# Moving the core-parity branch behind the opening of a layer-norm, WKV and mixture kernel

## The chip, the cores and the metric

The kernel runs on all eight cores of one Trainium2 chip. Each core has its own TensorE (PE), VectorE (DVE), ScalarE (ACT), GpSimd (POOL) and SyncE (SP), each with an instruction stream of its own, and 16 DMA engines. The time is the device time of the slowest core, in microseconds (us). Even cores (0, 2, 4, 6) and odd cores (1, 3, 5, 7) run different programs, so the slowest kind sets the result.

## The reference

The input `x` has 4 sequences of 4096 tokens with 1024 features, in float32. Everything starts from one layer normalization.

```
xn  = layernorm(x)
k, v, r = xn Wk^T, xn Wv^T, sigmoid(xn Wr^T)
kv  = k * v
wkv[t] = state[t] + exp(time_first) * kv[t]
state[t+1] = exp(-exp(time_decay)) * state[t] + kv[t]
s   = (r * wkv) Wo^T
g   = silu(sum over 8 chosen adapters of weight * (W xn + b))
y   = x + s * g
```

The scan over tokens is a recurrence within one sequence. The eight adapters of the second part are summed into one 1024 by 1024 matrix, since the sum over adapters can be taken of the weights.

## The kernel before

A pair of cores has one sequence. The even core computes tokens 0 to 2559, five chunks of 512 tokens (`FIRST`, line 102). The odd core computes tokens 2560 to 4095, three main chunks; because the recurrence needs a state, it first runs five warm chunks over tokens 0 to 2559, in which it needs only k, v and the scan, no r (`SECOND`, line 104). So an odd core runs 64 k and 64 v products of 8 matmuls and 24 r products, an even core 40 of each, and both then have the output products.

A chunk is four tiles of 128 tokens (`TPC`). A tile of rows is loaded by SP, `stats` on DVE takes mean and variance (line 334), `scale_and_shift` on POOL turns them into a scale and a shift with three small instructions (line 533), `normalize` on ACT writes the bf16 tile `xn` (line 437), eight transposes on PE bring it into a PSUM bank (line 231), and DVE or ACT copies it into `xnt`, the moving side of the products. The program of each engine is written out by hand with semaphores, and every engine executes in its own order.

The **opening** is what comes ahead of the loop over chunks. On PE it is 16 spin matmuls on zeroes, then for each of four tiles the transposes and 3 spin matmuls (lines 263 to 269). On DVE it is a memset that releases PE, the statistics of four tiles, their copies and small constants (lines 347 to 374). On ACT it is two exponentials, four normalizations, half of the last copy and one more exponential (lines 449 to 459). On POOL it is a memset, a wait for the second tile of rows, `load_w(0)`, four times `scale_and_shift` (lines 560 to 565); after that come `load_w(1)` to `load_w(7)`, a wait for the end of PE's opening, the first two mixture loads, and the loop.

`load_w(eb)` loads and converts one block of the k, v and r weights from float32 to bf16 on a queue that POOL issues to. An odd core loads only the k and v part (1 MB of float32) and the r parts later (`wr_at`); an even core loads all three parts (1.5 MB). Tiles 4 to 8 have row buffers of their own; SP issues the load of tile t when weight block t - 2 has landed (line 515), so the weight loads pace the next rows.

Parity decides which program an engine runs: `either` (line 589) reads the core's number, takes it modulo 2 and compares. The odd program is in the `If`, the even one in the `Else` behind it. PE, DVE and POOL call it first of all, ACT behind its two small loads, SP behind the loads of the first four tiles. `xnt_slot` says which of the five `xnt` buffers a chunk uses: buffer 0 for chunk 0 of an even core, 3 for chunk 0 of an odd core.

Of the kernel before, what the change touches and what calls it, by code (L numbers as in the profile page):

```python
# [10 lines left out]
AF = mybir.ActivationFunctionType  # L11
ALU = mybir.AluOpType
# [3 lines left out]
P = 128  # L16
# [19 lines left out]
class Half:  # L36
# [17 lines left out]
    def xnt_slot(self, c):  # L54
        return c - self.n_warm if c >= self.n_warm else self.n_main + c % 2

# [52 lines left out]
def build_program():  # L109
# [58 lines left out]
    q_x = [sem(f"q_x{i}") for i in range(N_ROWS)]  # L168
    q_w = [sem(f"q_w{i}") for i in range(NB)]
    q_wr = [sem(f"q_wr{i}") for i in range(2)]  # L170
    q_wo = [sem(f"q_wo{i}") for i in range(2)]
# [46 lines left out]
    def transposed(half, t, lo=0, hi=NB):  # L218
# [3 lines left out]
                [:, lo:hi, tb * P:(tb + 1) * P])  # L222

    def tensor_program(e, half):
        def spin(count):
            for _ in range(count):
                mm = e.matmul(pk[0][:], wst[0][:, 0:P], wst[0][:, 0:CH],
                              start=True, stop=True)
            return mm

        def transposes(t, bank, upper):
            e.wait_ge(a_norm, t + 1)
            if t > TPC:
                e.wait_ge(a_xnt, t - TPC)
            for db in range(NB):
                to = bank if db < NB // 2 else upper
                tr = e.transpose(to[:, db * P:(db + 1) * P],  # L237
                                 xn[t % 2][:, db * P:(db + 1) * P], s_ident[:])
            tr.then_inc(t_tr, 1)

        def product(bank, weights, base, moving):
# [20 lines left out]

        e.wait_ge(v_warm, 1)
        spin(16)
        e.wait_ge(q_ident, 16)
        for t in range(TPC):
            transposes(t, head_bank[t], head_bank[t] if t < TPC - 1 else last_head_bank)
            mm = spin(3)
        mm.then_inc(t_warm, 1)
        for c in range(half.n_chunk):  # L270
            m = c - half.n_warm
            rows = xnt[half.xnt_slot(c)]
            if c:
                e.wait_ge(a_xnt, TPC * c)
            else:
                e.wait_ge(a_head, 1)
                e.wait_ge(v_xnt, TPC)
            for eb in range(NB):
                n = NB * c + eb
                if c == 0:  # L280
                    e.wait_ge(q_w[eb], 16)
# [12 lines left out]
                t = tile_at(n, half.tiles())  # L294
                if t is not None:
                    transposes(t, pt, pt)
                if n in half.mix_at:
                    mix(half.mix_at[n])
# [16 lines left out]
        for gi, (kind, m, ob) in enumerate(half.rest):  # L315
            if gi >= 2:
                e.wait_ge(a_silu, gi - 1)
            for db in range(NB):
                mm = e.matmul(pk[gi % 2][:],  # L319
                              w_m[:, db * D + ob * P: db * D + (ob + 1) * P],  # L320
                              xnt[m][:, db * CH:(db + 1) * CH],
                              start=(db == 0), stop=(db == NB - 1))
# [9 lines left out]

    def vector_program(e, half):
        def stats(t):
            e.wait_ge(q_x[half.rows_at(t)], 16 * half.rows_use(t))
            if t >= 2:
                e.wait_ge(v_mv, t - 1)
            for h in range(2):
                e.bn_stats(s_st[t % 2][:, 6 * h:6 * (h + 1)],  # L339
                           row_buf[half.rows_at(t)][:, h * CH:(h + 1) * CH]  # L340
                           ).then_inc(v_stat, 1)
            e.wait_ge(v_stat, 2 * t + 2)
            if t >= 2:
                e.wait_ge(g_nmr, t - 1)
            e.bn_aggr(s_mv[t % 2][:], s_st[t % 2][:]).then_inc(v_mv, 1)  # L345

        e.memset(wst[0][:, 0:CH], 0.0).then_inc(v_warm, 1)
        e.memset(carry[:], 0.0).then_inc(v_zero, 1)
        for t in range(TPC):
            stats(t)  # L350
        for t in range(TPC):
            e.wait_ge(t_tr, t + 1)
            first, bank = (0, head_bank[t]) if t < TPC - 1 else (NB // 2, last_head_bank)
            e.tensor_copy(transposed(half, t, first),
                          bank.rearrange("p (d t) -> p d t", t=P)[:, first:NB]
                          ).then_inc(v_xnt, 1)
# [16 lines left out]
        e.wait_ge(a_consts, 2)  # L373
        e.wait_ge(v_zero, 1)
        for c in range(half.n_chunk):
            m = c - half.n_warm
            for eb in range(NB):
# [35 lines left out]
                if t is not None:  # L413
                    stats(t)
        e.wait_ge(v_outr, NB * half.n_main)
        e.wait_ge(v_carry, NB * half.n_chunk)
        si = len(half.ahead)
        for gi, (kind, m, ob) in enumerate(half.rest):
# [7 lines left out]
            else:  # L426
# [7 lines left out]
                            in1=xt_sb[gi % 6], op=ALU.add).then_inc(v_y, 1)  # L434

    def scalar_program(e, half):
        def normalize(t):
            e.wait_ge(g_nmr, t + 1)
            if t >= 2:
                e.wait_ge(t_tr, t - 1)  # L440
            e.activation(xn[t % 2][:], row_buf[half.rows_at(t)], AF.Identity,  # L441
                         bias=s_nmr[t % 2][:], scale=s_rstd[t % 2][:]).then_inc(a_norm, 1)

        def keep_transposed(t):
# [3 lines left out]

        e.wait_ge(q_cst, 16)
        e.activation(s_expd[:], s_cst[:, C_TDEC:C_TDEC + 8], AF.Exp).then_inc(a_expd, 1)  # L450
        e.activation(s_eu[:], s_cst[:, C_TFIR:C_TFIR + 8], AF.Exp).then_inc(a_consts, 1)
        for t in range(TPC):
            normalize(t)
        e.wait_ge(t_tr, TPC)
        e.copy(transposed(half, TPC - 1, 0, NB // 2),
               head_bank[TPC - 1].rearrange("p (d t) -> p d t", t=P)[:, 0:NB // 2]
               ).then_inc(a_head, 1)
        e.wait_ge(v_neg, 1)
        e.activation(s_dec[:], s_expd[:], AF.Exp).then_inc(a_consts, 1)
        for c in range(half.n_chunk):  # L460
            m = c - half.n_warm
            for eb in range(NB):
# [15 lines left out]
                if t is not None:  # L478
                    normalize(t)
                if n in half.mix_at:  # L480
# [24 lines left out]
    def sync_program(e, half):  # L505
# [23 lines left out]
        for i in range(4):  # L529
            e.wait_ge(q_out[i], 16 * len(half.rest) // 4)  # L530

    def gpsimd_program(e, half):
        def scale_and_shift(t):
            e.wait_ge(v_mv, t + 1)
            if t >= 2:
                e.wait_ge(a_norm, t - 1)
                e.wait_ge(g_nmr, t - 1)
            e.tensor_scalar(out=s_vep[t % 2][:], in0=s_mv[t % 2][:, 1:2], scalar1=EPS,  # L538
                            scalar2=1.0, op0=ALU.add, op1=ALU.mult).then_inc(g_vep, 1)
            e.wait_ge(g_vep, t + 1)  # L540
            e.tensor_tensor(out=s_rstd[t % 2][:], in0=s_vep[t % 2][:], in1=s_half[:],  # L541
                            op=ALU.pow).then_inc(g_rstd, 1)
            e.wait_ge(g_rstd, t + 1)
            e.tensor_scalar(out=s_nmr[t % 2][:], in0=s_mv[t % 2][:, 0:1],  # L544
                            scalar1=s_rstd[t % 2][:], scalar2=-1.0,
                            op0=ALU.mult, op1=ALU.mult).then_inc(g_nmr, 1)

        def load_mix(u):
# [15 lines left out]
        for t in range(TPC):  # L564
            scale_and_shift(t)
        for eb in range(1, NB):
# [4 lines left out]
        for n in range(NB * half.n_chunk + len(half.ahead)):  # L571
            t = tile_at(n + half.lead, half.tiles())
            if t is not None:
                scale_and_shift(t)
            if n in half.wr_at:
# [19 lines left out]
    with nc.Block() as block:  # L595
        @block.tensor
        def _(e):
            either(e, tensor_program)

        @block.vector  # L600
        def _(e):
            either(e, vector_program)

        @block.scalar
        def _(e):
            e.dma_start(out=s_cst[:], in_=d_cst).then_inc(q_cst, 16)
            e.dma_start(out=s_ident[:], in_=d_identb).then_inc(q_ident, 16)
            either(e, scalar_program)

# [6 lines left out]
        @block.gpsimd  # L616
        def _(e):
            either(e, gpsimd_program)

# [62 lines left out]
```

## Time and profile before

| | us |
|---|---|
| median of 3 runs | 411.35 |
| lowest and highest of them | 410.87, 452.77 |
| the profiled execution's own time | 411.76 |
| its span, core 5, the slowest | 410.0 |
| spans of the odd cores | 408.0 to 410.0 |
| spans of the even cores | 398.1 to 399.7 |

The profiled execution is another execution than the three timed ones. Its time is 1.76 us more than the span of its slowest core, which is what lies around the span. On core 5 PE is busy for 385.0 us (94%), DVE 254.7 us (62%), ACT 146.5 us (36%) and POOL 65.8 us (16%). The rows below give starts and durations in us from the start of the span; a name such as `outr` in a load of rows is the memory that serves as row buffer early on.

### The profile page before, as it was taken

Reading aid. Unit: us, or ns where it says so; the run is one execution under the profiler, and the core shown is the slowest. Engines: PE = TensorE matmul, PEld = TensorE weight load, DVE = VectorE, ACT = ScalarE, POOL = GpSimd, SP = SyncE. Lnnn points to the kernel's source line nnn. Section 1 sums busy time; section 2 is a strip of 40 time slices with the busy share of each in tenths; the row PEclk is TensorE's granted clock in tenths of the full one; section 3 lists DMA queues with packets and bytes.
Section 4 is the critical chain, followed back from the end, with each engine's and each line's share of the span. In section 5 each row is a group of like instructions: output and inputs, shape, how many; then the busy total and the mean of one; then the engine's idle time right before and its main releaser. Section 6 shows DMA issues by size and latency. Waiting matters only on the chain.

```text
span 410.0 us, 6559 instructions; the slowest of 8 cores (398.1 to 410.0 us)
## 1 busy us (share of the span) xinstructions
PE 385.0 (94%) x2012; PEld 176.2 (43%) x2012; DVE 254.7 (62%) x426; ACT 146.5 (36%) x195; POOL 65.8 (16%) x129
## 2 busy tenths in 40 slices
PE   4698967999999999999999999999999999999993
PEld 1343423444444444444444444444444444444441
DVE  2653738886786786787777787756666544333332
ACT  1520543545445445445433444332222322222220
POOL 0711312222222233222111112210000000000000
PEclk9898989999999999999999999999999999999999
DMA  6499996227366598957617606987500154445421
GB/s 195 86 190 203 220 199 201 62 94 155 90 169 153 109 210 173 217 166 159 150 53 135 124 0 111 181 225 153 103 2 1 39 163 137 154 154 159 146 77 58
DMA packets 16649, 55.11 MB, mean 134 GB/s; under 512 B 2016, under 2 KB 2016, under 8 KB 14304
## 3 DMA queue, kind: packets, MB, share of 16 engines
q0 software_dynamic: 4800, 25.17, 34.9%
q1 hardware_dynamic: 11520, 29.37, 22.2%
q8 instruction: 18, 0.29, 0.3%
q10 hardware_dynamic: 288, 0.10, 0.1%
q14 instruction: 23, 0.19, 0.1%
HBM read 73.50 MB, written 6.29 MB: 195 GB/s over the span
## 4 chain that ended last, share of the span: by engine, by line
PE 82%; DMA 12%; POOL 2%; issue 1%; DVE 1%; ACT 0%; SPq 0%; POOLq 0%; DVEq 0%; ACTq 0%
PE pv L243 33%; PE pk L243 24%; PE pk L319 10%; PE pr L243 10%; DMA w_kvr<-w 6%; DMA xbuf<-x 4%; PE pt L237 3%; PE pm L256 2%; DMA outr<-x 2%; POOL w_kvr L557 1%; POOL s_rstd L541 1%; POOL s_nmr L544 0%; DVE s_st L339 0%; ACT xn L441 0%; POOL s_vep L538 0%
## 5 line engine op out<-in xcount | busy, mean ns | idle before, releaser
L243 PE MATMUL pv<-xnt,w_kvr 128*128 128x512 bf16 x512 | 124.5, 387 | 4.7 <-DVE kv_sb L385 4.7
L243 PE MATMUL pk<-xnt,w_kvr 128*128 128x512 bf16 x512 | 121.5, 380 | 1.7 <-ACT xnt L446 1.4
L392 DVE TENSOR_TENSOR_SCAN y_sb<-s_dec,carry,kv_sb 128x512 f32<-128x512 f32 x64 | 82.3, 1285 | 5.5 <-DVE kv_sb L385 0.5
L243 PEld LDWEIGHTS pv<-xnt,w_kvr 128*128 128x128 bf16 x512 | 50.6, 99 | 67.9 <-issue 10.1
L385 DVE TENSOR_TENSOR kv_sb<-k_sb,pv 128x512 f32<-128x512 f32 x64 | 44.0, 688 | 49.7 <-PE pv L243 48.1
L243 PEld LDWEIGHTS pk<-xnt,w_kvr 128*128 128x128 bf16 x512 | 47.7, 98 | 60.0 <-issue 10.4
L467 ACT COPY k_sb<-pk 128x512 f32<-128x512 f32 x64 | 37.5, 585 | 58.3 <-PE pk L243 58.3
L319 PE MATMUL pk<-xnt,w_m 128*128 128x512 bf16 x192 | 45.4, 379 | 0.0
L243 PE MATMUL pv<-outr,w_o 128*128 128x512 bf16 x192 | 45.4, 379 | 0.0
L243 PE MATMUL pr<-xnt,w_kvr 128*128 128x512 bf16 x192 | 45.4, 379 | 0.0
L493 ACT ACTIVATE k_sb<-pk,s_bias 128x512 f32<-128x512 f32 x24 | 16.5, 689 | 62.4 <-PE pk L319 62.4
L472 ACT ACTIVATE r_sb<-pr 128x512 bf16<-128x512 f32 x24 | 14.4, 598 | 65.8 <-PE pr L243 65.8
L446 ACT COPY xnt<-pt 128x1024 bf16<-128x1024 bf16 x28 | 28.3, 1012 | 26.3 <-PE pt L237 26.3
L538 POOL TENSOR_SCALAR s_vep<-s_mv 128x1 f32<-128x1 f32 x32 | 6.0, 187 | 175.0 <-DVE s_mv L345 174.6
L339 DVE BATCH_NORM_STATS2 s_st<-outr 128x6 f32<-128x512 f32 x40 | 25.7, 685 | 11.3 <-DMA outr<-x 11.1
L441 ACT ACTIVATE xn<-outr,s_nmr,s_rstd 128x1024 bf16<-128x1024 f32 x20 | 24.8, 1241 | 17.1 <-POOL s_nmr L544 17.1
L319 PEld LDWEIGHTS pk<-xnt,w_m 128*128 128x128 bf16 x192 | 18.8, 98 | 22.6
L243 PEld LDWEIGHTS pv<-outr,w_o 128*128 128x128 bf16 x192 | 18.8, 98 | 22.6
L243 PEld LDWEIGHTS pr<-xnt,w_kvr 128*128 128x128 bf16 x192 | 18.8, 98 | 22.6
L544 POOL TENSOR_SCALAR s_nmr<-s_mv,s_rstd 128x1 f32<-128x1 f32 x32 | 24.9, 779 | 5.6 <-POOL s_rstd L541 5.6
L237 PE MATMUL pt<-s_ident,xn 128*128 128x128 bf16 x232 | 17.8, 220 | 5.7 <-ACT xn L441 5.7
L429 DVE TENSOR_TENSOR y_sb<-k_sb,pv 128x512 f32<-128x512 f32 x12 | 8.3, 688 | 22.8 <-PE pv L243 22.8
(49 smaller groups left out, 209.1 us busy)
## 6 DMA issues: line engine op xcount, KB each, us to landing
wst<-wsel POOLq DMA_DIRECT2D x16, 1024.0 KB, 9.3
outr<-x SPq DMA_DIRECT2D x20, 512.0 KB, 8.5
xbuf<-x SPq DMA_DIRECT2D x12, 512.0 KB, 6.6
xbuf<-xt SPq DMA_DIRECT2D x24, 256.0 KB, 3.2
w_kvr<-w POOLq DMA_DIRECT2D x8, 512.0 KB, 12.1
yt<-kv_sb SPq DMA_DIRECT2D x12, 256.0 KB, 2.2
yt<-y_sb SPq DMA_DIRECT2D x12, 256.0 KB, 2.3
w_kvr<-w POOLq DMA_DIRECT2D x2, 1024.0 KB, 17.5
```

Source lines behind the costliest of these rows:

```text
L237: tr = e.transpose(to[:, db * P:(db + 1) * P], xn[t % 2][:, db * P:(db + 1) * P], s_ident[:])
L243: mm = e.matmul(bank[:], weights[:, base + db * P: base + (db + 1) * P], moving[:, db * CH:(db + 1) * CH], start=(db == 0), stop=(db == NB ...
L319: mm = e.matmul(pk[gi % 2][:], w_m[:, db * D + ob * P: db * D + (ob + 1) * P], xnt[m][:, db * CH:(db + 1) * CH], start=(db == 0), stop=(db ...
L339: e.bn_stats(s_st[t % 2][:, 6 * h:6 * (h + 1)], row_buf[half.rows_at(t)][:, h * CH:(h + 1) * CH]).then_inc(v_stat, 1)
L385: e.tensor_tensor(out=kv_sb[n % 2][:], in0=k_sb[n % 2][:], in1=pv[n % 2][:], op=ALU.mult).then_inc(v_kv, 1)
L392: e.tensor_tensor_scan(out=y_sb[n % 2][:, 1:1 + CH], data0=s_dec[:, eb:eb + 1].broadcast_to((P, CH)), data1=kv_sb[n % 2][:], initial=carry ...
L441: e.activation(xn[t % 2][:], row_buf[half.rows_at(t)], AF.Identity, bias=s_nmr[t % 2][:], scale=s_rstd[t % 2][:]).then_inc(a_norm, 1)
L446: e.copy(transposed(half, t), pt[:].rearrange("p (d t) -> p d t", t=P)).then_inc(a_xnt, 1)
L467: e.copy(k_sb[n % 2][:], pk[n % 2][:]).then_inc(a_k, 1)
L472: e.activation(r_sb[n % 2][:], pr[n % 2][:], AF.Sigmoid).then_inc(a_r, 1)
L493: e.activation(k_sb[gi % 2][:], pk[gi % 2][:], AF.Silu, bias=s_bias[:, ob:ob + 1]).then_inc(a_silu, 1)
L544: e.tensor_scalar(out=s_nmr[t % 2][:], in0=s_mv[t % 2][:, 0:1], scalar1=s_rstd[t % 2][:], scalar2=-1.0, op0=ALU.mult, op1=ALU.mult).then_i ...
```

## The change

The opening of PE, DVE, ACT and POOL becomes a function of its own (`tensor_opening`, `vector_opening`, `scalar_opening`, `gpsimd_opening`) that both kinds of cores run, and each of these engines calls `either` behind it. SP stays as it was. To make the opening the same for both kinds:

- chunk 0 of an even core now uses `xnt` buffer 3, and its later chunks count on from there modulo 5;
- POOL's opening loads the k and v part of weight block 0 on every core. An even core loads the r part of block 0 as its first step behind the branch, with a semaphore `q_r0`, on which PE waits ahead of its first r product;
- the second program of an odd core is otherwise as it was.

The core of the diff, of the calls and of POOL:

```
     def xnt_slot(self, c):
-        return c - self.n_warm if c >= self.n_warm else self.n_main + c % 2
+        if c >= self.n_warm:
+            return (c - self.n_warm + 3 * (not self.n_warm)) % MAX_MAIN
+        return self.n_main + c % 2
...
+    def tensor_opening(e):
+        e.wait_ge(v_warm, 1)
+        spin(e, 16)
+        e.wait_ge(q_ident, 16)
+        for t in range(TPC):
+            transposes(e, t, head_bank[t], head_bank[t] if t < TPC - 1 else last_head_bank)
+            mm = spin(e, 3)
+        mm.then_inc(t_warm, 1)
...
                 if m >= 0:
                     if half.wr_at and m == 0 and eb % 4 == 0:
                         e.wait_ge(q_wr[eb // 4], 16)
+                    if not half.wr_at and n == 0:
+                        e.wait_ge(q_r0, 16)
...
+    def gpsimd_opening(e):
+        e.memset(s_half[:], -0.5).then_inc(g_half, 1)
+        e.wait_ge(g_half, 1)
+        e.wait_ge(q_x[1], 16)
+        e.dma_start(out=w_kvr[:, 0:2 * D], in_=d_w[0, :, 0:2 * D]).then_inc(q_w[0], 16)
+        for t in range(TPC):
+            scale_and_shift(e, t)
+
     def gpsimd_program(e, half):
...
-        e.memset(s_half[:], -0.5).then_inc(g_half, 1)
-        e.wait_ge(g_half, 1)
-        e.wait_ge(q_x[1], 16)
-        load_w(0)
-        for t in range(TPC):
-            scale_and_shift(t)
+        if not half.wr_at:
+            e.dma_start(out=w_kvr[:, 2 * D:W_EB], in_=d_w[0, :, 2 * D:W_EB]).then_inc(q_r0, 16)
         for eb in range(1, NB):
             load_w(eb)
         e.wait_ge(t_warm, 1)
...
         @block.tensor
         def _(e):
+            tensor_opening(e)
             either(e, tensor_program)
 
         @block.vector
         def _(e):
+            vector_opening(e)
             either(e, vector_program)
 
         @block.scalar
         def _(e):
             e.dma_start(out=s_cst[:], in_=d_cst).then_inc(q_cst, 16)
             e.dma_start(out=s_ident[:], in_=d_identb).then_inc(q_ident, 16)
+            scalar_opening(e)
             either(e, scalar_program)
...
         @block.gpsimd
         def _(e):
+            gpsimd_opening(e)
             either(e, gpsimd_program)
```

## Rows read from the trace of the kernel before

**Rows 1.** Spans and mean granted TensorE clock of three of the cores.

```profile
core 0: 399.7 us, clock 1.000
core 3: 408.1 us, clock 0.993
core 5: 410.0 us, clock 0.983
```

**Rows 2.** Chain of waits of core 5, first 75 us: start, duration, what.

```profile
19.93 23.37 DMA w_kvr<-w
...
43.36 18.45 DMA xbuf<-x
...
61.97 1.30 DVE s_st L339 x2
```

**Rows 3.** Timeline of core 5: start, duration, instruction, idle time before and releaser.

```profile
3.87 0.10 POOL L560 MEMSET s_half<- 128x1 f32 x1 [3.18 <-issue]
...
6.94 1.29 DVE L339 BATCH_NORM_STATS2 s_st<-outr 128x6 f32<-128x512 f32 x2 [2.40 <-DMA outr<-x]
...
10.71 0.66 POOL L557 DMA_DIRECT2D w_kvr<-w  x1 [6.74 <-DMA outr<-x]
...
17.23 3.80 POOL L557 DMA_DIRECT2D w_kvr<-w  x7 [0.17 <-issue]
...
21.14 1.89 PE L243 MATMUL pk<-xnt,w_kvr 128*128 128x512 bf16 x8 [0.39 <-ACT xnt L455]
...
39.38 3.49 PE L243 MATMUL pv<-xnt,w_kvr 128*128 128x512 bf16 x8 [1.86 <-DVE kv_sb L385]
```

**Rows 4.** Stretches of core 5: length, busy per engine, clock, DMA share, GB/s.

```profile
16.00:18.00 2.00, 2.00 (x13) 1.16 (x11) 0.69 (x1) 1.83 (x2) 1.57 (x4) 0.50 0.00 0
21.00:68.00 47.00, 38.54 (x185) 17.07 (x186) 25.00 (x48) 14.97 (x19) 8.92 (x18) 0.90 0.98 208
68.00:300.00 232.00, 232.00 (x1283) 107.46 (x1281) 172.57 (x287) 100.55 (x134) 48.17 (x87) 1.00 0.61 134
```

**Rows 5.** Line 590, the branch, core 5: durations in ns, start in us.

```profile
L590 POOLq TENSOR_LOAD <-partition_id_ptr x1: 853/853/853, 1.0 to 1.0; - x1
L590 PEldq TENSOR_LOAD <-partition_id_ptr x1: 1900/1900/1900, 1.2 to 1.2; - x1
L590 POOLq TENSOR_LOAD <-partition_id x1: 1717/1717/1717, 1.9 to 1.9; - x1
L590 ACTq TENSOR_LOAD <-partition_id_ptr x1: 2867/2867/2867, 2.0 to 2.0; - x1
L590 PEldq TENSOR_LOAD <-partition_id x1: 2126/2126/2126, 3.1 to 3.1; - x1
L590 POOLq ALU_OP  x1: 59/59/59, 3.7 to 3.7; - x1
L590 ACTq TENSOR_LOAD <-partition_id x1: 2777/2777/2777, 4.9 to 4.9; - x1
L590 SPq TENSOR_LOAD <-partition_id x1: 637/637/637, 7.6 to 7.6; - x1
```

**Rows 6.** The same issue of weight blocks 1 to 7 in the timeline of core 3.

```profile
15.32 3.80 POOL L557 DMA_DIRECT2D w_kvr<-w  x7 [0.17 <-issue]
```

**Rows 7.** Timeline of core 0, an even core: the same columns.

```profile
10.17 0.10 POOL L560 MEMSET s_half<- 128x1 f32 x1 [9.48 <-issue]
...
12.38 1.28 ACT L450 ACT_TABLE_LOAD   x1 [12.38 <-issue]
...
20.73 3.80 POOL L557 DMA_DIRECT2D w_kvr<-w  x7 [0.17 <-issue]
...
24.11 1.89 PE L243 MATMUL pk<-xnt,w_kvr 128*128 128x512 bf16 x8 [0.39 <-ACT xnt L455]
```

**Rows 8.** Line 590 on core 0: the compares of PE and ACT.

```profile
L590 PEldq COMPARE_BRANCH  x1: 5918/5918/5918, 6.8 to 6.8; - x1
L590 ACTq COMPARE_BRANCH  x1: 50/50/50, 8.1 to 8.1; - x1
```

More of the change, by code:

```diff
@@ L169, in build_program @@
     q_w = [sem(f"q_w{i}") for i in range(NB)]
+    q_r0 = sem("q_r0")
     q_wr = [sem(f"q_wr{i}") for i in range(2)]
@@ L222, in transposed, with spin, transposes @@
                 [:, lo:hi, tb * P:(tb + 1) * P])
-    def tensor_program(e, half):
[L225 to L239, printed above, removed]
+    def spin(e, count):
+        for _ in range(count):
+            mm = e.matmul(pk[0][:], wst[0][:, 0:P], wst[0][:, 0:CH],
+                          start=True, stop=True)
+        return mm
+    def transposes(e, t, bank, upper):
+        e.wait_ge(a_norm, t + 1)
+        if t > TPC:
+            e.wait_ge(a_xnt, t - TPC)
+        for db in range(NB):
+            to = bank if db < NB // 2 else upper
+            tr = e.transpose(to[:, db * P:(db + 1) * P],
+                             xn[t % 2][:, db * P:(db + 1) * P], s_ident[:])
+        tr.then_inc(t_tr, 1)
+    def tensor_opening(e):
[6 more added lines that the diff above has]
+        mm.then_inc(t_warm, 1)
+    def tensor_program(e, half):
         def product(bank, weights, base, moving):
@@ L261, in mix @@
             mm.then_inc(t_mix, 1)
-        e.wait_ge(v_warm, 1)
-        spin(16)
-        e.wait_ge(q_ident, 16)
-        for t in range(TPC):
-            transposes(t, head_bank[t], head_bank[t] if t < TPC - 1 else last_head_bank)
-            mm = spin(3)
-        mm.then_inc(t_warm, 1)
         for c in range(half.n_chunk):
@@ L295, in tensor_program @@
                 if t is not None:
-                    transposes(t, pt, pt)
+                    transposes(e, t, pt, pt)
                 if n in half.mix_at:
@@ L320, in tensor_program @@
                               w_m[:, db * D + ob * P: db * D + (ob + 1) * P],
-                              xnt[m][:, db * CH:(db + 1) * CH],
+                              xnt[half.xnt_slot(half.n_warm + m)]
+                              [:, db * CH:(db + 1) * CH],
                               start=(db == 0), stop=(db == NB - 1))
@@ L331, in tensor_program, with stats, vector_opening @@
                 si += 1
[L333 to L345, printed above, removed]
+    def stats(e, half, t):
+        e.wait_ge(q_x[half.rows_at(t)], 16 * half.rows_use(t))
+        if t >= 2:
+            e.wait_ge(v_mv, t - 1)
+        for h in range(2):
+            e.bn_stats(s_st[t % 2][:, 6 * h:6 * (h + 1)],
+                       row_buf[half.rows_at(t)][:, h * CH:(h + 1) * CH]
+                       ).then_inc(v_stat, 1)
+        e.wait_ge(v_stat, 2 * t + 2)
+        if t >= 2:
+            e.wait_ge(g_nmr, t - 1)
+        e.bn_aggr(s_mv[t % 2][:], s_st[t % 2][:]).then_inc(v_mv, 1)
+    def vector_opening(e):
         e.memset(wst[0][:, 0:CH], 0.0).then_inc(v_warm, 1)
@@ L349, in vector_program @@
         for t in range(TPC):
-            stats(t)
+            stats(e, FIRST, t)
         for t in range(TPC):
@@ L353, in vector_program @@
             first, bank = (0, head_bank[t]) if t < TPC - 1 else (NB // 2, last_head_bank)
-            e.tensor_copy(transposed(half, t, first),
+            e.tensor_copy(transposed(FIRST, t, first),
                           bank.rearrange("p (d t) -> p d t", t=P)[:, first:NB]
@@ L374, in vector_program @@
         e.wait_ge(v_zero, 1)
+    def vector_program(e, half):
         for c in range(half.n_chunk):
@@ L413, in vector_program @@
                 if t is not None:
-                    stats(t)
+                    stats(e, half, t)
         e.wait_ge(v_outr, NB * half.n_main)
@@ L434, in vector_program, with normalize, scalar_opening @@
                             in1=xt_sb[gi % 6], op=ALU.add).then_inc(v_y, 1)
-    def scalar_program(e, half):
[L437 to L442, printed above, removed]
+    def normalize(e, half, t):
+        e.wait_ge(g_nmr, t + 1)
+        if t >= 2:
+            e.wait_ge(t_tr, t - 1)
+        e.activation(xn[t % 2][:], row_buf[half.rows_at(t)], AF.Identity,
+                     bias=s_nmr[t % 2][:], scale=s_rstd[t % 2][:]).then_inc(a_norm, 1)
+    def scalar_opening(e):
+        e.wait_ge(q_cst, 16)
+        e.activation(s_expd[:], s_cst[:, C_TDEC:C_TDEC + 8], AF.Exp).then_inc(a_expd, 1)
+        e.activation(s_eu[:], s_cst[:, C_TFIR:C_TFIR + 8], AF.Exp).then_inc(a_consts, 1)
+        for t in range(TPC):
+            normalize(e, FIRST, t)
+        e.wait_ge(t_tr, TPC)
+        e.copy(transposed(FIRST, TPC - 1, 0, NB // 2),
+               head_bank[TPC - 1].rearrange("p (d t) -> p d t", t=P)[:, 0:NB // 2]
+               ).then_inc(a_head, 1)
+        e.wait_ge(v_neg, 1)
+        e.activation(s_dec[:], s_expd[:], AF.Exp).then_inc(a_consts, 1)
+    def scalar_program(e, half):
         def keep_transposed(t):
@@ L447, in keep_transposed @@
                    pt[:].rearrange("p (d t) -> p d t", t=P)).then_inc(a_xnt, 1)
[L449 to L459, printed above, removed]
         for c in range(half.n_chunk):
@@ L478, in scalar_program @@
                 if t is not None:
-                    normalize(t)
+                    normalize(e, half, t)
                 if n in half.mix_at:
@@ L530, in sync_program, with scale_and_shift @@
             e.wait_ge(q_out[i], 16 * len(half.rest) // 4)
-    def gpsimd_program(e, half):
[L533 to L546, printed above, removed]
+    def scale_and_shift(e, t):
+        e.wait_ge(v_mv, t + 1)
+        if t >= 2:
+            e.wait_ge(a_norm, t - 1)
+            e.wait_ge(g_nmr, t - 1)
+        e.tensor_scalar(out=s_vep[t % 2][:], in0=s_mv[t % 2][:, 1:2], scalar1=EPS,
+                        scalar2=1.0, op0=ALU.add, op1=ALU.mult).then_inc(g_vep, 1)
+        e.wait_ge(g_vep, t + 1)
+        e.tensor_tensor(out=s_rstd[t % 2][:], in0=s_vep[t % 2][:], in1=s_half[:],
+                        op=ALU.pow).then_inc(g_rstd, 1)
+        e.wait_ge(g_rstd, t + 1)
+        e.tensor_scalar(out=s_nmr[t % 2][:], in0=s_mv[t % 2][:, 0:1],
+                        scalar1=s_rstd[t % 2][:], scalar2=-1.0,
+                        op0=ALU.mult, op1=ALU.mult).then_inc(g_nmr, 1)
+    def gpsimd_opening(e):
[3 more added lines that the diff above has]
+        e.dma_start(out=w_kvr[:, 0:2 * D], in_=d_w[0, :, 0:2 * D]).then_inc(q_w[0], 16)
+        for t in range(TPC):
+            scale_and_shift(e, t)
+    def gpsimd_program(e, half):
         def load_mix(u):
@@ L573, in gpsimd_program @@
             if t is not None:
-                scale_and_shift(t)
+                scale_and_shift(e, t)
             if n in half.wr_at:
```

1 line of the change is left out of this document (removed).

## The prediction

> **What bounds the kernel now.** I read the spans of the cores first. The odd core 5 ends 10.3 us after the even core 0 (410.0 against 399.7) [rows 1], so only what the change does to odd cores counts, until it costs even cores about 12 us. The stretches of core 5 come next. From 68 to 300 us PE is busy for all of its 232.00 us; from 21 to 68 us it is busy for 38.54 of 47.00 us while the DMA share is 0.98 [rows 4]. So there are two phases: a first one paced by transfers, with 8.46 us of idle PE in it, and a second one that is pure PE work and ends later by as much as it starts later. The chain of waits says what the first phase hangs on: weight transfers from 19.93 to 43.30, then the load of one tile of rows from 43.36 to 61.81, then its statistics [rows 2]; the transposes and products follow. The head of that chain is POOL's issue of weight blocks 1 to 7 at 17.23 [rows 3], and from 16 to 18 us the DMA share is 0.00 [rows 4]: the DMA engines stand idle and wait for this very issue.
>
> A second core confirms it. Core 3 issues the same seven loads at 15.32, 1.91 us ahead of core 5 [rows 3, 6], and its span is 1.9 us shorter [rows 1]. I take a delay of this issue to be worth its full length at the end.
>
> **Odd cores, ahead of the opening.** The branch leaves the front of POOL, DVE, PE and ACT. On core 5 POOL's first own instruction then moves from 3.87 to about 1.1. Nothing follows from it: POOL waits for the second tile of rows until 10.71 and DVE sits idle for 2.40 us before the first tile, which arrives at 6.94 [rows 3]. SP issued those rows before its own branch and still does. The gain is 0. PE's spin starts and ends earlier and its idle time before the first transposes grows. The cost I take as 0, because POOL's four scale-and-shifts run on rows and statistics and need only the normalizations of two tiles before, not the pace of the transposes; if that cover were gone, the opening's matmuls would run at the lower of the two clocks, which is granted anyway from 16 to 18 us (0.50) [rows 4].
>
> **Odd cores, behind the opening: POOL.** This is the term that counts. Between the last scale-and-shift, ending at 17.07, and the issue at 17.23 there now stand two dependent register loads of the core's number, a modulo and a compare. On core 5 today they are 0.853 + 1.717 + 0.059 us, and from the first load's start at 1.0 to POOL's memset at 3.87 it is 2.85 us [rows 3, 5]. The price depends on the traffic. Loads that started while rows were just being issued took longer: 1.717 on POOL, 2.867 + 2.777 on ACT. The first one on POOL, before any traffic, took 0.853, and SP's second one, at 7.6 us, took 0.637 [rows 5]. At 17 us the core's own DMA engines are idle [rows 4], so the nearest rows are the quick ones: 0.853 + 0.637 = 1.49, with modulo, compare and gaps of 0.2 about 1.7. Other cores are in their openings at the same time and may have their first weight block in flight, so I go slightly up, to **2.0 us**. The ends that I keep are 1.5 us and 5.8 us (ACT's two loads, 5.64, with the modulo and compare). The odd arm lies directly behind the compare, and the memset of 3.87 starts about 0.1 us behind the modulo at 3.7, so no fetch is added.
>
> The Trainium skill prices such a load lower: "Runtime: NRT & Kernel Launch", Instruction fetch mechanics, has about 200 ns per register. Three registers are loaded here, which as an estimate by that page would make the term 0.6 us, some 0.8 with the rest, and the sum 412.2. No row of line 590 comes near it, so the rows stand.
>
> Queued behind POOL's branch are the seven weight loads, the first two mixture loads and all later POOL work; SP's loads of tiles 4 to 8 wait for weight blocks and move with them. Nothing is late in their place: the DMA queue itself was the wait.
>
> **Odd cores: PE, DVE, ACT.** PE's opening ends at about 20.7 and its sequencer meets the branch a little earlier. Its two loads cost 1.900 + 2.126 = 4.03 us at the front [rows 5]; now they run beside weight traffic, so I take 4 us and keep 1.3 to 5.6. The first product moves from 21.14 [rows 3] to about 25. The pause may drop the clock: behind a 1.86 us pause eight products took 3.49 us instead of 1.89 [rows 3], 1.6 us more. Together 5.6 us late, against 8.46 us of idle PE in this phase plus the 2.0 us by which the transfers move. Cost 0; without that cover it would be up to 5.6 - 2.0 = 3.6 us. DVE's and ACT's branches fall into the time before the first k product can be copied out, which itself comes 4 us later: 0.
>
> **Even cores.** They lose a late start (POOL's memset at 10.17 instead of 3.87, 6.3 us of fetching the far arm [rows 3, 7]) and get the fetch back behind the opening. POOL: opening done at 17.07 as on core 5, branch 2.0, fetch 4.2 (ACT: compare at 8.15, next instruction at 12.38) to 6.3, the r part of block 0 0.66: blocks 1 to 7 at 24.1 to 26.2, against 20.73 [rows 7, 8], 3.4 to 5.5 us later. PE: 20.7 + 4.0 + 5.92 (its compare with the fetch in it [rows 8]) = 30.7 against 24.11, 6.6 us later. Even unabsorbed, that is a span of 399.7 + 6.6 = 406.3, under the odd 412.0. Worth 0 in the metric.
>
> **Sum.** The profiled execution took 411.76, of which 410.0 is span. 411.76 + 0 + 2.0 + 0 + 0 = 413.8. The median of the timed runs, 411.35, stands 0.41 lower, so the forecast for the new median is **413.4 us**, 0.5% slower. That is within 2%, about what a measurement of this kernel can tell from no change.
>
> **The rivals.** *A, the delay is swallowed or the read is nearly free.* The weight stream would have slack, or the cores would spread out and disturb each other less, or the reads would go at the quickest row, 2 x 0.637. Against it: the DMA share of 0.00 just before the issue and the pair of cores 3 and 5. Time 411.4 to 412.6, around 412.1; the figure that the page "Runtime: NRT & Kernel Launch" gives for a register load leads here too. Chance 0.18.
>
> *B, the register loads are as slow as ACT's.* Other cores' traffic decides, not the core's own. POOL then needs 5.8 us: 411.35 + 5.8 = 417.2, or with PE's lag not covered somewhere from 415 up. For it: POOL, PE and ACT each needed 1.7 us or more for their second load [rows 5]. Chance 0.13.
>
> *C, the other side of 2%: the far jump of the even cores in a full DMA queue.* Today the fetch takes place beside 2 MB of rows. In the new place PE's fetch comes when weight and row loads hold all 16 engines, and a load of rows took 18.45 us to land there [rows 2]. If an instruction block waited as long, PE's first product on an even core would be at 20.7 + 4.0 + 18.45 = 43.2, 19.1 us later, and the time 399.7 + 19.1 + 1.76 = 420.6. It decides from about 12.3 us of delay on. Against it: POOL's weight loads wait for POOL's own fetch, until 24.1 to 26.2, so PE's fetch, from 24.7, starts about level with them and not behind a full queue. The Trainium skill has the mechanism ("Runtime: NRT & Kernel Launch", Instruction fetch mechanics: a taken branch to outside the fetched window stalls on a DMA fetch), and the 6.3 us of POOL agree. Chance 0.04.
>
> *D, faster by over 2%.* It would need 8.2 us off the odd cores, whose opening waits for rows and not for the branch. Chance 0.01.
>
> **How the numbers follow.** Forecast case (POOL 1.5 to 3.5 us late, 412.8 to 414.9) 0.64, A 0.18, B 0.13, C 0.04, D 0.01. Faster 0.01; slower by over 2%, above 419.6, is C and a tail of B, 0.04; the rest, 0.95, is within 2%. The range takes in the forecast, A and most of B: 410.8 to 417.2.
>
> **What would show it.** On odd cores the two register loads of POOL at about 17 us, 1.5 to 2.0 us together, the seven weight loads issued at 19.2, the statistics of the last buffered tile (61.97) at 64, PE without idle time from about 70 and the same work behind it. PE's first product at about 25, its idle time before 68 us smaller. On even cores DVE and PE active from about 2 us, the weight loads at 24 to 26. The forecast is wrong if an odd core issues its weight loads as early as now, if its end does not move with that issue, or if an even core becomes the slowest.

## Result and profile after

The changed kernel takes 412.7 us (median of 16 runs, 411.32 to 413.35) against 411.2 us for the kernel before (16 runs, 410.27 to 452.77). The ratio is 1.0033, 95% interval 1.0021 to 1.0045: about 1.4 us slower, within the 2% that count as no change. Timed once more on another chip, beside later experiments, it gave 412.26 against 411.83, ratio 1.0007, interval 0.9990 to 1.0025. The two intervals together leave the loss between nothing and 0.45%. Runs in which one die ran slow are left out of the ratios and of the means of spans below.

The profiled execution's span is 411.2 us. These are the spans of four cores, with their mean granted clock:

```profile
core 0: 402.6 us, clock 0.983
core 1: 411.2 us, clock 0.986
core 2: 404.1 us, clock 0.979
core 5: 411.1 us, clock 0.985
```

Odd cores still set the time; core 0 has gained no time by its early opening, it ends 2.9 us later than in [rows 1]. Core 5 answers to the rows of before best, since it was the slowest there. First its chain of waits, as in [rows 2]:

```profile
21.25 22.81 DMA w_kvr<-w
...
44.12 18.64 DMA xbuf<-x
...
62.93 1.30 DVE s_st L346 x2
```

Then its timeline, as in [rows 3]:

```profile
10.30 0.66 POOL L563 DMA_DIRECT2D w_kvr<-w  x1 [9.13 <-DMA outr<-x]
...
18.55 3.80 POOL L577 DMA_DIRECT2D w_kvr<-w  x7 [1.70 <-issue]
...
21.62 1.89 PE L255 MATMUL pk<-xnt,w_kvr 128*128 128x512 bf16 x8 [0.39 <-ACT xnt L460]
...
33.08 3.31 PE L255 MATMUL pk<-xnt,w_kvr 128*128 128x512 bf16 x8 [4.39 <-ACT k_sb L479]
```

The idle time ahead of weight blocks 1 to 7 has grown from 0.17 to 1.70 us: 1.53 us are the branch. The issue moved by 1.32 us (17.23 to 18.55), the statistics of tile 8 by 0.96 us and the end of core 5 by 1.1 us. Core 5 is one of four: on cores 1, 3 and 7 the branch costs the same, but the rows of the opening also land at other times than before. Their issue moved by 2.27, 1.25 and 3.12 us and their spans by +2.1, -1.3 and +1.7 us. On average over the four odd cores the issue came 2.0 us later (16.2 to 18.2) and the end 0.9 us later. The branch of core 5, line 606 now, durations in ns:

```profile
L606 POOLq TENSOR_LOAD <-partition_id_ptr x1: 849/849/849, 16.5 to 16.5; - x1
L606 POOLq TENSOR_LOAD <-partition_id x1: 457/457/457, 17.4 to 17.4; - x1
L606 PEldq TENSOR_LOAD <-partition_id_ptr x1: 1020/1020/1020, 18.5 to 18.5; - x1
L606 PEldq TENSOR_LOAD <-partition_id x1: 562/562/562, 19.6 to 19.6; - x1
L606 ACTq TENSOR_LOAD <-partition_id_ptr x1: 7764/7764/7764, 21.4 to 21.4; - x1
L606 DVEq TENSOR_LOAD <-partition_id_ptr x1: 6820/6820/6820, 22.4 to 22.4; - x1
L606 ACTq TENSOR_LOAD <-partition_id x1: 1610/1610/1610, 29.2 to 29.2; - x1
```

POOL and PE read the core's number in 1.3 and 1.6 us, before the weights are in flight; ACT and DVE start 3 to 4 us after POOL's issue, and their first read alone takes 7.8 and 6.8 us. ACT cannot copy a product out meanwhile, and PE waits 4.39 us for it at 33.08. Yet the end does not see this wait. Two stretches of core 5, as in [rows 4]:

```profile
21.00:68.00 47.00, 35.90 (x178) 15.91 (x176) 24.50 (x51) 16.10 (x20) 10.22 (x20) 0.96 1.01 210
70.00:300.00 230.00, 230.00 (x1274) 106.56 (x1273) 170.76 (x284) 98.33 (x132) 48.16 (x87) 1.00 0.61 135
```

PE is now idle for 11.10 us of this transfer-paced phase instead of 8.46 and never behind it.

One regularity carries all that follows. On core 5 the span less the start of the statistics of tile 8 is 410.0 - 61.97 = 348.0 before and 411.1 - 62.93 = 348.2 after. It is 348.0 to 349.4 on every odd core of every kernel below whose trace has the records of that tile, save e8, where something else decides. So an odd core's time is three terms: when POOL issues its weight blocks, how long it takes from there to tile 8 (the **stage**), and 348.1 us. The stage of core 5 was 44.7 us before and is 44.4 us after.

### The profile page after: what moved, and what is told of

It reads as the page before. It is cut to its first block, busy times and chain, and to the rows that moved or that the text cites. A ratio compares the mean times of both kernels' runs of the same rounds, so it can differ in the third digit from the quotient of the medians.

```text
span 411.2 us, 6559 instructions; the slowest of 8 cores (400.1 to 411.2 us)
## 1 busy us (share of the span) xinstructions
PE 382.3 (93%) x2012; PEld 175.0 (43%) x2012; DVE 254.8 (62%) x426; ACT 146.5 (36%) x195; POOL 65.8 (16%) x129
## 4 chain that ended last, share of the span: by engine, by line
PE 82%; DMA 12%; POOL 2%; issue 1%; DVE 1%; ACT 0%; POOLq 0%; SPq 0%; DVEq 0%; ACTq 0%
PE pv L255 33%; PE pk L255 24%; PE pk L326 10%; PE pr L255 10%; DMA w_kvr<-w 6%; DMA xbuf<-x 4%; PE pt L239 3%; DMA outr<-x 2%; PE pm L268 2%; POOL s_rstd L552 1%; POOL w_kvr L577 1%; POOL s_nmr L555 0%; DVE s_st L346 0%; ACT xn L450 0%; POOL s_vep L549 0%
## 5 line engine op out<-in xcount | busy, mean ns | idle before, releaser
L255 PE MATMUL pv<-xnt,w_kvr 128*128 128x512 bf16 x512 | 120.9, 379 | 5.1 <-DVE kv_sb L395 5.1
L395 DVE TENSOR_TENSOR kv_sb<-k_sb,pv 128x512 f32<-128x512 f32 x64 | 44.0, 687 | 55.8 <-PE pv L255 44.4
L239 PEld LDWEIGHTS pt<-s_ident,xn 128*128 128x128 bf16 x232 | 15.3, 99 | 19.7 <-issue 14.3
```

The source lines that it names most:

```text
L239: tr = e.transpose(to[:, db * P:(db + 1) * P], xn[t % 2][:, db * P:(db + 1) * P], s_ident[:])
L255: mm = e.matmul(bank[:], weights[:, base + db * P: base + (db + 1) * P], moving[:, db * CH:(db + 1) * CH], start=(db == 0), stop=(db == NB ...
L395: e.tensor_tensor(out=kv_sb[n % 2][:], in0=k_sb[n % 2][:], in1=pv[n % 2][:], op=ALU.mult).then_inc(v_kv, 1)
```

## Experiments

The expectations name three theories. **P**: the change costs what POOL's reads cost ahead of the weight blocks, and a delay of that issue counts in full. **Q**: it costs what the reads of ACT and DVE cost by stalling PE. **K**, formed after e2: even and odd cores slow each other's transfers down, so the length of the stage on an odd core depends on when even cores do theirs.

The table has for each kernel the ratio to the kernel before, and by how much the mean span of its odd and of its even cores differs from that of the kernel before on the same chip, in us. The two means behind such a difference make it uncertain by 0.3 to 0.7 us on odd cores.

| kernel | ratio (95%) | odd | even |
|---|---|---|---|
| e1 POOL's branch in front | 1.0052 (1.0027 to 1.0078) | -0.7 | +12.0 |
| e2 only POOL's behind | 0.9987 (0.9963 to 1.0010) | -1.5 | +7.8 |
| e3 POOL reads twice | 1.0074 (1.0048 to 1.0099) | +2.5 | +4.0 |
| e4 all read early | 1.0002 (0.9981 to 1.0022) | +0.2 | +1.0 |
| e5 before, even cores late | 0.9923 (0.9896 to 0.9950) | -2.8 | +5.7 |
| e6 before, block 1 early | 0.9956 (0.9937 to 0.9974) | -1.5 | -2.8 |
| e7 e4 with block 1 early | 0.9977 (0.9954 to 1.0000) | -1.6 | -2.6 |
| e8 arms exchanged | 1.0092 (1.0063 to 1.0121) | +4.3 | +1.0 |
| e9 e6 with even cores late | 0.9914 (0.9891 to 0.9937) | -3.5 | +0.9 |
| e10 e7 with even cores late | 0.9892 (0.9873 to 0.9911) | -4.9 | +3.5 |
| e11 the change again | 1.0007 (0.9990 to 1.0025) | +0.4 | +3.3 |
| e12 the change, even cores late | 0.9978 (0.9959 to 0.9997) | -1.5 | +8.2 |

### e1 and e2: one half of the change each

```
# e1, in the changed kernel
-            gpsimd_opening(e)
-            either(e, gpsimd_program)
+            def whole(e, half):
+                gpsimd_opening(e)
+                gpsimd_program(e, half)
+            either(e, whole)
# e2: the same for tensor, vector and scalar instead of gpsimd
```

> POOL takes its branch ahead of its opening again, PE, DVE and ACT keep theirs behind the opening. Theory P (the change costs what POOL's two reads of the core number cost ahead of weight blocks 1 to 7, 1.5 us): POOL issues these blocks at the old time, the ratio goes from 1.0033 back to 1.000, about 411.2 us. Theory Q (the reads of ACT and DVE, which took 9.4 and 8.0 us behind the opening, cost the time by stalling PE): the ratio stays at 1.003, about 412.6 us.

> The complement: only POOL takes its branch behind the opening; PE, DVE and ACT take theirs first, as in the kernel before. Theory P: the whole loss is there, ratio 1.003 to 1.004, about 412.6 us. Theory Q: ratio 1.000, about 411.2 us. Even cores should then be slower than in the kernel before, since their opening starts late and the weight blocks also pay the fetch of the far arm, but still under the odd cores.

By their ratios both go against P and are what Q says: e1 stays up (1.0052, with 1.003 inside its interval) and e2 is at 1.000 within its own. The cores tell another story, and neither theory had it. In e1, where PE, ACT and DVE have their reads behind the opening, Q wants slower odd cores. They were 0.7 us faster than before, though the first product came late (at 27.07 on core 3, against 18.34 before); the change repeated in e11 was 0.4 us slower, 1.1 us apart. That is P's side. But the even cores rose by 12 us and became the slowest, so the time went up instead of down. Line 606 on its core 2, an even one, and the first product there:

```profile
L606 PEldq TENSOR_LOAD <-partition_id_ptr x1: 7541/7541/7541, 21.4 to 21.4; - x1
...
L606 PEldq TENSOR_LOAD <-partition_id x1: 2487/2487/2487, 29.0 to 29.0; - x1
...
L606 PEldq COMPARE_BRANCH  x1: 6664/6664/6664, 31.7 to 31.7; - x1
```

```profile
38.72 3.57 PE L255 MATMUL pk<-xnt,w_kvr 128*128 128x512 bf16 x8 [15.60 <-issue]
```

POOL has no branch in its way here and fills the DMA queue first; PE's two reads then take 10.0 us and its jump 6.66 us, and the first product waits until 38.72. This is the mechanism of rival C, a far jump beside the weight loads, at work. In the change it came about in part: PE's jump took 7.3 to 7.6 us on cores 2 and 6, whose PE met it at about 24 us, and 3.5 to 3.6 us on cores 0 and 4, whose PE met it at 19, ahead of POOL's issue at 20.0 and 19.7.

In e2 odd cores issued their blocks as late as in the change (core 5 at 18.92) and yet ended 1.5 us earlier than before in the mean. Timeline and chain of its core 5:

```profile
18.92 3.80 POOL L577 DMA_DIRECT2D w_kvr<-w  x7 [1.88 <-issue]
```

```profile
21.62 20.07 DMA w_kvr<-w
...
41.75 17.80 DMA xbuf<-x
```

The stage is 59.70 - 18.92 = 40.8 us instead of 44.7; on cores 1 and 7 it is 41.9 and 42.4, against 43.9 and 44.7 before. What differs around it is the even cores: their POOL, late and with a slow read and jump, issued their weight blocks at 27.6 to 31.8, against 20.5 to 20.9 in the kernel before. That is where theory K came from; P as I had it, with the full length of any delay, falls.

The slow read itself deserves a look. On core 0, an even one, POOL's two loads, and the stretch in which they ran:

```profile
L606 POOLq TENSOR_LOAD <-partition_id_ptr x1: 4080/4080/4080, 20.3 to 20.3; - x1
L606 POOLq TENSOR_LOAD <-partition_id x1: 1983/1983/1983, 24.5 to 24.5; - x1
```

```profile
20.00:26.00 6.00, 5.56 (x50) 3.37 (x49) 3.50 (x16) 3.17 (x4) 0.48 (x2) 1.00 0.00 0
```

The core's own DMA engines moved nothing, and the reads took 6.1 us, while the odd cores moved 168 to 202 GB/s each. It is what rival B supposed, that other cores' traffic decides, though no run changes that traffic alone.

### e3 and e4: more of the read, and none of it

```
# e3
             gpsimd_opening(e)
+            e.partition_id() % 2
             either(e, gpsimd_program)
# e4, on PE, DVE, ACT and POOL
+            odd = e.partition_id() % 2 == 1
             gpsimd_opening(e)
-            either(e, gpsimd_program)
+            either(e, gpsimd_program, odd)
```

> The changed kernel with one more pair of reads of the core number on POOL ahead of its branch (result unused), 1.3 us by the changed kernel's rows. Theory P: a delay of this issue is worth its full length, so 1.3 us more than the changed kernel, ratio 1.0065, about 413.9 us. Theory Q: no more than the changed kernel, ratio 1.0033, about 412.6 us.

> All four engines read the core number and compute parity first of all; the compare and branch stay behind the opening. Theory P: POOL issues weight block 1 on an odd core about 1.4 us earlier than in the changed kernel, ratio 1.000, about 411.2 us; DVE and ACT have no stall of 8 to 9 us. Even cores keep their early opening and their fetch behind it. Theory P with a gain: if the read beside the first rows also holds back nothing, no more than 411.2. Rival: the compare and branch itself, not the reads, holds the issue back (the sequencer drains or refetches), ratio stays near 1.003.

In e3 the time moved as P said, in e4 POOL's wait did. In e3 that wait ahead of the blocks grew again, here on core 7:

```profile
20.47 3.80 POOL L577 DMA_DIRECT2D w_kvr<-w  x7 [3.14 <-issue]
```

From 1.70 to 3.14 us it is 1.44 us, and the ratio rose from 1.0033 or 1.0007 (the two timings of the change) to 1.0074, by 1.7 to 2.8 us. In e4 the wait ahead of the blocks on core 5 is 0.33 us, the compare takes 0.04 us, and the ratio is 1.0002. So in POOL's wait the read is the cost, and the compare and branch is not. Its issues come at 17.0 us in the mean over the odd cores, against 18.2 in the change and 16.2 before. In the time e4 lies below the change's first timing (1.0033) and cannot be told from the second (1.0007). Q is out: in e1 odd cores have the reads of ACT and DVE behind the opening and are faster than before, in e3 the time rises by a read on POOL alone, and in the change the 4.39 us that PE waits for ACT leave its end where POOL's issue puts it. e4 says nothing on Q, since it takes away both reads.

By the Trainium skill's price of a register load ("Runtime: NRT & Kernel Launch", Instruction fetch mechanics, about 200 ns per register) the three registers would take 0.6 us, as an estimate; the rows have 1.3 us on POOL with all cores' queues nearly quiet and 9.4 us for ACT beside the weights.

### e5: even cores late

```
# in the kernel before, POOL; s_idle and g_idle are declared above
             scale_and_shift(t)
+        if not half.wr_at:
+            for i in range(12):
+                e.tensor_tensor(out=s_idle[:], in0=s_vep[1][:], in1=s_half[:],
+                                op=ALU.pow).then_inc(g_idle, 1)
+                e.wait_ge(g_idle, i + 1)
         for eb in range(1, NB):
             load_w(eb)
```

> The kernel before, with one thing added on even cores alone: between POOL's opening and weight block 1 stand 12 dependent one-column powers, about 0.74 us each (0.56 and the gap of 0.18), 9 us together. Odd cores execute the same program as before. Theory K (the transfers of even and odd cores slow each other down, so what an odd core's weight stage takes depends on when the even cores start theirs): odd cores issue blocks 1 to 7 at the old times, but reach the statistics of tile 8 after about 41 us instead of 44.5, and end about 3 us earlier, near 406; even cores end about 408, time about 409.5. Theory P alone (each core's stage has its own pace): odd cores unchanged, 411.2 us.

K holds, and the kernel beats the one before and the changed one: 409.14 us against 412.04, ratio 0.9923, by doing nothing useful on four cores for 9 us. Odd cores run the very program of before and end 2.8 us earlier. Timeline of core 5:

```profile
16.66 3.80 POOL L559 DMA_DIRECT2D w_kvr<-w  x7 [0.17 <-issue]
...
57.49 1.29 DVE L341 BATCH_NORM_STATS2 s_st<-xbuf 128x6 f32<-128x512 f32 x2 [4.06 <-DMA xbuf<-x]
```

The stage is 40.8 us, and 41.9 and 42.3 us on cores 3 and 7, against 44.7, 44.8 and 44.7 before. The whole stage of core 5 in the kernel before, and then in e5:

```profile
17.23:61.97 44.74, 37.72 (x184) 17.08 (x182) 21.31 (x46) 15.28 (x19) 11.12 (x21) 0.88 0.98 192
```

```profile
16.66:57.49 40.83, 33.65 (x186) 15.51 (x187) 21.05 (x44) 15.25 (x19) 11.10 (x21) 1.00 1.00 206
```

The last two columns are the DMA share and GB/s. Over the stages that can be read, odd cores moved 8.4 to 8.8 MB each time, at 189 to 194 GB/s before and 202 to 207 in e5. Two shorter stretches of core 5, of the kernel before,

```profile
20.00:30.00 10.00, 9.61 (x47) 4.19 (x45) 5.27 (x18) 1.97 (x4) 2.10 (x4) 1.00 1.06 190
30.00:40.00 10.00, 8.14 (x34) 3.34 (x33) 3.46 (x7) 1.17 (x2) 0.87 (x3) 0.86 1.00 204
```

and the same of e5:

```profile
20.00:30.00 10.00, 10.00 (x48) 4.51 (x46) 4.61 (x9) 1.76 (x3) 1.51 (x3) 1.00 1.06 224
30.00:40.00 10.00, 8.21 (x44) 3.71 (x43) 5.59 (x10) 2.55 (x4) 1.74 (x4) 1.00 1.05 238
```

The same stretches of core 0, an even one, before and then in e5:

```profile
20.00:30.00 10.00, 9.42 (x61) 4.71 (x60) 5.63 (x19) 4.11 (x6) 5.25 (x11) 1.00 0.69 107
30.00:40.00 10.00, 9.50 (x45) 4.27 (x45) 5.87 (x12) 3.18 (x5) 0.00 (x0) 1.00 1.01 152
```

```profile
20.00:30.00 10.00, 8.90 (x57) 4.06 (x54) 4.80 (x18) 4.00 (x6) 7.54 (x16) 1.00 0.05 11
30.00:40.00 10.00, 1.83 (x5) 0.72 (x6) 1.75 (x4) 1.68 (x2) 4.77 (x9) 0.67 0.80 131
```

On core 5 the share is full in both kernels, 1.00 to 1.06, but the same 16 engines move 224 and 238 GB/s instead of 190 and 204. In the first stretch the even cores move 1 to 58 GB/s each in e5, against 107 to 116 before. In the second they are loading again (issues at 28.2 to 31.8), 103 to 147 against 152 to 166. Core 7 is an exception in the first stretch, 188 GB/s against 199. A short stretch can also hold another mix of weights and rows, so the proof is the whole stage and not these rates. A full DMA share does not say that a core's transfers are at their own limit. Where even and odd cores meet, in the memory or on the way to it, no run shows.

### e6 and e7: weight block 1 into the idle stretch

```
# e6, in the kernel before, POOL
         load_w(0)
+        load_w(1)
         for t in range(TPC):
             scale_and_shift(t)
-        for eb in range(1, NB):
+        for eb in range(2, NB):
             load_w(eb)
# e7: e4, with the k and v parts of blocks 0 and 1 in gpsimd_opening
```

> The kernel before, with weight block 1 issued right behind block 0, ahead of the four scale-and-shifts; blocks 2 to 7 follow where blocks 1 to 7 stood. It fills the stretch in which the DMA engines stood idle (share 0.00 from 16 to 18 us). Theory P: the stage is paced by the total of its transfers, of which one of seven weight blocks has moved into idle time, so odd cores end 2 to 3 us earlier, 408.5 us. Theory K: all cores do it, the idle time is common to all, so the same. Rival: the block delays the third and fourth tile of rows and POOL's own issue by 0.6 us, and the stage gains nothing, 411.2 us or more.

> The kernel with the reads of the core number first (e4) and the k and v parts of weight blocks 0 and 1 both in the shared opening; an even core loads both r parts behind its branch. By P: e4's time less 2 to 3 us, 408.5 us, as e6; even cores about 400. If it beats e6, the early opening of even cores is worth something by itself.

Right in kind, smaller in size: 0.9956 and 0.9977, 1.8 and 0.9 us, where 2 to 3 were expected. From 16 to 18 us the DMA share of core 5 in e6 is 0.79, with 158 GB/s, where it was 0.00 [rows 4]; the idle time has been used. e7 is not ahead of e6, so no gain of the shared opening by itself is seen, even with its read out of the way.

### e8: the far jump on odd cores

```
-        with e.If(e.partition_id() % 2 == 1):
-            program(e, SECOND)
-        with e.Else():
-            program(e, FIRST)
+        with e.If(e.partition_id() % 2 == 0):
+            program(e, FIRST)
+        with e.Else():
+            program(e, SECOND)
```

> The changed kernel with the two arms exchanged: the even program directly behind the compare, the odd one behind it, so that odd cores take the far jump. On even cores of the changed kernel POOL needed about 3.0 us from its compare to its next instruction, PE 3.6 us. Theory P: odd cores issue their weight blocks 3 us later still, at about 21.5, ratio 1.010, about 415.3 us, less by up to 1 us where theory K holds, since even cores then are ahead by 3 us. Rival: the price of the arm is small against transfers, 412.6 us.

Ratio 1.0092, 416.24 us, close to what P expected. Core 5, POOL and PE's first product:

```profile
22.01 3.80 POOL L577 DMA_DIRECT2D w_kvr<-w  x7 [5.30 <-issue]
```

```profile
33.47 3.57 PE L255 MATMUL pk<-xnt,w_kvr 128*128 128x512 bf16 x8 [12.84 <-issue]
```

5.30 less 1.70 makes the far arm 3.6 us longer than the near one for POOL. The first product comes 12 us later than in the change, and the span less the start of tile 8's statistics is 345.1 to 345.2 us on all four odd cores (413.9 less 68.82 on core 1): something other than this tile set the end. It is not the late first product alone, which on core 3 came at 23.79 already. What it is stays open, and with it the rule of the three terms for delays of this size.

### e9 to e12: together, and the change alone again

e9 is e6 and e10 is e7, each with 10 of the powers of e5 on even cores; e11 is the changed kernel; e12 is the changed kernel with the 12 powers of e5. In e10 and e12 the powers also stand ahead of the r parts of the even cores.

> The kernel before with both single changes that helped: weight block 1 ahead of the scale-and-shifts (e6) and even cores later, here by 10 powers, about 7.4 us (e5). By P and K together: odd cores end at 405 to 405.5 (e6's 407.1 less what e5 gained for odd cores), even cores at 397.3 + 7.4 = 404.7, time about 407.5, ratio 0.989. Rival: the two gains are one and the same (both fill or empty the same stretch), ratio 0.992 as e5.

> e7 (reads first, blocks 0 and 1 in the shared opening) with the even cores later by 10 powers. By P and K the same as e9, 407.5 us, ratio 0.989. If the shared opening is worth something in itself it is below e9.

> The changed kernel itself, beside e9, e10 and e12 on one chip, since its first timing was on another one. It should give 1.003 to 1.004 again.

> The changed kernel with its even cores later by the 12 powers of e5, about 9 us. Read on the odd cores alone. By K their stage loses about 2.5 us, as in e5, so they end at about 407.5, which is about 1.5 us (the two reads on POOL) above the odd cores of e5. Even cores, 402.6 + 9, may set the time at 411 to 413. Rival: with the even cores out of the way the reads cost nothing on odd cores, 406, as e5.

e10 is the best kernel found: 407.32 us against 411.83, ratio 0.9892. Chain of waits of its core 5:

```profile
19.32 18.34 DMA w_kvr<-w
37.72 18.40 DMA xbuf<-x
56.28 1.30 DVE s_st L348 x2
```

Against [rows 2] the weights, six blocks behind the issue and not seven, take 18.34 instead of 23.37 us, and tile 8 has its statistics 5.69 us earlier. e9 gave 408.58; the intervals of the two meet, so that e10 is ahead of e9 is likely and not shown. The even cores of e9 ended 0.9 us later than those of the kernel before, and those of e6 2.8 us earlier, so 7.4 us of idling cost them 3.7 us: they too have waits to absorb a delay.

e11 was expected at 1.003 to 1.004 and came out at 1.0007, its interval overlapping the first one's. e12 says best what the change costs an odd core once even cores are out of the way: odd cores 1.5 us faster than before, those of e5 2.8 us faster, each against the kernel before on its own chip and uncertain by 0.5 us. The difference, 1.2 us, is near the 1.53 us of POOL's branch. The even cores were expected to set the time at 411 to 413 us; they and the odd ones ended about level, at 410.6.

## Why the prediction came out right, and where it missed

The forecast was 413.4 us, 2.05 us up, in a range of 410.8 to 417.2; measured were 412.7 us and 1.4 us up by the ratio. The number alone does not say which case came true: 412.7 lies just under the forecast case (412.8 to 414.9) and just over rival A (411.4 to 412.6), and the second timing, 1.0007, lies in A. What follows goes by the rows.

- **Odd cores decide, and by the transfer phase.** Right: the chain after has the same links, and 348 us of unchanged work stand behind them.
- **Ahead of the opening, 0.** Right for the end. DVE started early and waited for rows. But the clock was lower ahead of the transposes, as feared: PE's 16 spin matmuls began at 1.88 instead of 5.68, PE then idled for 6.30 us instead of 3.43, and the granted clock on core 5 was 0.73 from 12 to 14 us and 0.50, its lower level, from 14 to 18, where before it was 1.00 from 12 to 14 and 0.91 from 14 to 16. The cover named, POOL's independence of PE, held.
- **POOL's term, 2.0 us.** Mis-sized: 1.53 us on core 5, from 1.68 to 1.72 less 0.17 on all four odd cores. The rows that I started from (0.853 and 0.637) were the near ones, the surcharge for other cores' traffic was not there. There was luck in it, for the reason given, the core's own idle DMA engines, is not enough. In e2 POOL's reads took 6.1 us on core 0 with its own share at 0.00; in the change every core was quiet at that point, with a share of at most 0.26 from 16 to 18 us. And the row of 0.637 was not a quiet one: the share of core 5 is 1.02 from 7 to 8 us. Which traffic makes a read slow stays open. Rival B's price is real; it did not come about on POOL, and ACT and DVE paid more than it.
- **The issue.** Forecast for 19.2, it came at 18.55 on core 5 and at 16.57 to 19.17 on the others; tile 8's statistics, forecast for 64, came at 62.93. In the mean of the four it came 2.0 us later, the forecast's own number, but only 1.5 of these are the branch; the rest is the landing of the rows, a term that the sum does not have.
- **A delay of the issue is worth its full length.** This step failed as a rule. It rested on two cores of one execution, which had the same even cores beside them. e2 delays the issue and is no slower, and e5 leaves it alone and gains 2.9 us; both put the even cores' transfers later. The rule holds roughly where even cores stay as they are (e12 against e5) or are delayed along with the odd ones (e3, whose 1.44 us cost the odd cores about 2). In the change even cores moved too, and ended 3 us later. That this made the odd stage shorter and turned 1.53 us into 0.4 to 1.4 us fits K, but the difference is as small as that between two timings, so it is argued and not shown. The half of rival A that I argued against, cores that disturb each other less, is real by e5.
- **PE, DVE and ACT on odd cores, 0.** Right in the sum, wrong in its parts. PE's reads took 1.58 us and not 4, and its first product came at 21.62 and not at 25; ACT's took 9.4 and DVE's 8.0 us, and both were said to fall into time before the first product can be copied out. They delayed PE by up to 4.39 us, which the 8.46 us of idle time covered.
- **Even cores, under the odd ones.** Right: 402.6 us on core 0, at most 404.1 in the profiled execution. In two of the 16 timed ones an even core took 406.8 and 407.2, a little over the 406.3 that were to be the bound, and an odd core was still slower. Two prices were off. POOL's jump took 3 us on core 0 (idle 4.21 us with the read) and up to 4.6 us (core 2) instead of 4.2 to 6.3:

```profile
20.00 0.62 POOL L581 DMA_DIRECT2D w_kvr<-w  x1 [4.21 <-issue]
```

PE's was worse on core 2, where it met the weights, and its first product there came at 32.44 and not by 30.7, while it came at 23.19 on core 0:

```profile
L606 PEldq TENSOR_LOAD <-partition_id_ptr x1: 3946/3946/3946, 18.4 to 18.4; - x1
...
L606 PEldq COMPARE_BRANCH  x1: 7610/7610/7610, 24.4 to 24.4; - x1
```

- **Rival C** had a chance of 0.04 and its mechanism was real: e1 makes it the bound at +12 us on even cores. The 0.04 for slower by over 2% was to hold both C, at 0.04, and a tail of B, so nothing was left for the tail.

## What to carry to other kernels

A branch on the core's number costs its two dependent reads where the engine meets it, and these took up to 10 us beside transfers here. Read the number while the engine has nothing to do and keep only the compare behind shared work. Where it does stand in the middle, put the arm of the slower cores directly behind the compare, and look at whose issue of transfers is queued behind it. When cores with unequal work share a transfer-bound stage, look at when the faster ones do their transfers; holding those back by 9 us was worth 0.8%, more than the whole branch.

## What the runs showed of the hardware

- A read of the core's number (two dependent register loads) took 1.3 us on POOL with all cores' DMA engines nearly idle, and 9.4 us on ACT, 8.0 us on DVE and 10.0 us on PE (e1) beside the core's weight transfers.
- It took 6.1 us on POOL of core 0 in e2 with the core's own DMA share at 0.00, while the odd cores moved 168 to 202 GB/s each.
- From POOL's compare to its next instruction behind a jump to the far arm, 3.0 to 4.7 us passed (even cores of the change, odd cores of e8). PE's compare with the jump took 3.5 to 3.6 us where it began ahead of the core's weight loads, and 6.7 to 7.6 us beside them (the change and e1). Into the near arm POOL's compare took 0.04 us.
- Odd cores with the same program moved 189 to 194 GB/s over the stage with even cores loading from 20.5 us on, and 202 to 207 GB/s with even cores loading from 28 to 32 us on. The DMA share was 0.96 to 1.00 in both cases.
